# Five rounds of message passing: the row scaling one group ahead, and two pick buffers

### What is the reference?

```python
h = relu(layernorm(x)); x = x + segsum(h[src], dst)                                  # hop 0
h = relu(layernorm(x))                                                               # hop 1, the relation hop
x = x + segsum((einsum('ni,rio->rno', h, W)[etype, src] + h_bias) * att, dst) + h @ loop_w
h = relu(layernorm(x))                                                               # hops 2 and 3
for _ in range(2): h = segsum(norm[:, None] * h[row], col)        # with self loops; norm from edge_weight
x = x + elu(h @ W2.T + b2)
h = relu(layernorm(x))                                                               # hop 4
x = x + ci * segsum(sigmoid(edge_attr @ ps_w.T) * (h * cj)[src], dst)
```

### Which lines change?

In the relation hop ScalarE scales the rows of group s+1 right behind its copy and store of the sum of group s, ahead of the quad copies of s+1; the rows of group 0 are scaled ahead of the loop. `pick` has two buffers, so VectorE may fill the picks of group n once the sum of group n-2 is done, where it waited for n-1. The loops are cut differently (the number of groups and blocks of each hop stays). Two waits are added in `general_hop`, a branch that this data does not take.

```diff
-PHASES = [[(17, 20, 6)], [(3, 5, 2), (61, 10, 2)], [(15, 15, 4), (1, 15, 4)], [(15, 15, 4), (1, 15, 4)], [(39, 10, 2)]]
+PHASES = [[(17, 20, 6)], [(1, 15, 6), (60, 10, 2), (1, 10, 2)], [(7, 30, 8), (1, 30, 8)], [(7, 30, 8), (1, 30, 8)], [(39, 10, 2)]]
...
-        pick = sb("pick", [P, K, WIN])
+        pick = sb("pick", [P, 2, K, WIN])
...
                 with act.If(fast == 1):
+                    if h == 1:
+                        scale(0, G, 0, 0)
                     for n, g, k, g0, k0 in phases(h):
...
-                                if h == 1:
-                                    scale(i, g, g0 + s, s % U)
                                 evacuate(h, i, g, g0 + s, s)
+                                if h == 1 and (n > 1 or g0 + s + 1 < G):
+                                    scale(i, g, g0 + s + 1, (s + 1) % U)
                                 if h == 1 and s % U == 0:
                                     gates(i, g // U, g0 // U + s // U)
...
-                    nc.tensor.matmul(acc[s % 2][0:WIN, 0:W], pick[:, k, :], rows[:, slot, k, 0:W],
+                    nc.tensor.matmul(acc[s % 2][0:WIN, 0:W], pick[:, n % 2, k, :], rows[:, slot, k, 0:W],
...
             def picks(h, i, g, n, slot):
                 at = (FIRST[h] + n) * K
-                dve.wait_ge(group_done, i * g + (BEFORE[h] + n + U))
+                dve.wait_ge(group_done, i * g + (BEFORE[h] + n + U - 1))
...
-                        last = nc.vector.tensor_scalar(pick[:, k, :], iota_row[:, 0:WIN], off[:, col], None,
+                        last = nc.vector.tensor_scalar(pick[:, n % 2, k, :], iota_row[:, 0:WIN], off[:, col], None,
                                                        ALU.is_equal)
...
             def general_hop(h):
                 q = general[h]
+                dve.wait_ge(table_ready, h + 1)
+                if h == 3:
+                    dve.wait_ge(rec_stored, 16 * (CH + 1 + CHG // 4))
```

More of the change, by code:

```diff
@@ L1102, in picks @@
                     if weighted[h]:
-                        last = nc.vector.tensor_scalar(pick[:, k, :], iota_row[:, 0:WIN], off[:, col], weight[:, col],
+                        last = nc.vector.tensor_scalar(pick[:, n % 2, k, :], iota_row[:, 0:WIN], off[:, col], weight[:, col],
                                                        ALU.is_equal, ALU.mult)
                     else:
-                        last = nc.vector.tensor_scalar(pick[:, k, :], iota_row[:, 0:WIN], off[:, col], None,
+                        last = nc.vector.tensor_scalar(pick[:, n % 2, k, :], iota_row[:, 0:WIN], off[:, col], None,
                                                        ALU.is_equal)
```

### What does the profiler show before the change?

The page is one execution under the profiler, slowest core; times in us unless marked ns, Lnnn a source line. Parts: engine busy times, 40 slices in busy tenths (PEclk is TensorE's granted clock), DMA queues, the critical chain, the costliest instruction groups (busy, mean ns, idle before and its releaser), DMA issues.

```text
span 13401.7 us, 334834 instructions
## 1 busy us (share of the span) xinstructions
PE 9790.3 (73%) x100358; PEld 8079.5 (60%) x100358; DVE 7958.9 (59%) x33887; ACT 3692.1 (28%) x10786; POOL 9056.4 (68%) x9275
## 2 busy tenths in 40 slices
PE   0888888786666666666666577776777668888887
PEld 0566666455555555555555466665676656666665
DVE  3677777566666667666666522222222267777776
ACT  0434434223333333333333200000000022222222
POOL 1677777336666666666666477776777647777776
PEclk9999999667777767777777788888888879999999
DMA  6211111244444444444444688888888811111112
GB/s 168 51 35 35 35 35 35 69 131 132 132 135 135 135 135 135 135 135 133 135 135 131 210 303 309 307 307 285 303 305 310 276 27 31 31 31 31 31 31 46
DMA packets 1141554, 1845.14 MB, mean 138 GB/s; under 512 B 514330, under 2 KB 726423, under 8 KB 1104455
## 3 DMA queue, kind: packets, MB, share of 16 engines
q1 hardware_dynamic: 427962, 1350.65, 27.7%
q0 software_dynamic: 297312, 309.50, 12.1%
q10 hardware_dynamic: 415136, 170.98, 5.3%
HBM read 1324.27 MB, written 542.05 MB: 139 GB/s over the span
## 4 chain that ended last, share of the span: by engine, by line
POOL 39%; PE 22%; issue 18%; ACT 6%; DMA 5%; ACTq 4%; DVE 4%; POOLq 1%; SPq 1%; DVEq 0%
POOL rows L551 39%; PE bank L848 12%; PE bank L815 5%; ACT rows L643 4%; DMA agg<-summed 3%; DMA rows<-table,idx_now 2%; PE bank L819 1%; PE bank L788 1%; PE bank L825 1%; ACT wide L663 1%; ACTq L650 1%; DVE attr L1048 1%; ACTq L653 1%; DMA wide<-agg 1%; ACTq L643 1%
## 5 line engine op out<-in xcount | busy, mean ns | idle before, releaser
L551 POOL DMA_INDIRECT rows<-table,idx_now x9175 | 8972.6, 978 | 4018.8 <-issue 3358.9
L848 PE MATMUL bank<-hot 128*128 128x196 f32 (+1 forms) x16448 | 4199.0, 395 | 395.1 <-ACT wide L663 271.2
L825 PE MATMUL bank<-wide,hs 128*64 128x64 f32 (+1 forms) x60368 | 3479.3, 262 | 385.1 <-issue 197.5
L848 PEld LDWEIGHTS bank<-hot 128*128 128x128 f32 (+1 forms) x16448 | 3098.2, 217 | 803.2 <-DVE hot L1132 300.1
L825 PEld LDWEIGHTS bank<-wide,hs 128*64 128x64 f32 x60368 | 2958.1, 147 | 872.6 <-issue 661.5
L663 ACT COPY wide<-bank 128x392 f32<-128x392 f32 x4928 | 2346.0, 486 | 3906.6 <-PE bank L848 3722.2
L815 PE MATMUL bank<-rows,pick 128*64 128x64 f32 (+1 forms) x18350 | 1609.6, 241 | 2222.6 <-DMA rows<-table,idx_now 1109.5
L815 PEld LDWEIGHTS bank<-rows,pick 128*64 128x64 f32 x18350 | 1380.1, 153 | 2671.5 <-ACT rows L643 1338.5
L1132 DVE TENSOR_SCALAR hot<-iota_row,rec 128x196 f32<-128x196 f32 x6592 | 2665.3, 404 | 0.0
L1131 DVE TENSOR_SCALAR hot<-iota_row,rec 128x128 f32<-128x128 f32 x6592 | 1868.7, 283 | 34.0 <-issue 17.9
L1110 DVE COPY idx_now<-idx_all 128x5 int32 x1835 | 330.4, 180 | 2512.1 <-DMA rows<-table,idx_now 2510.8
(11 more groups left out here) (144 smaller groups left out, 1680.2 us busy)
## 6 DMA issues: line engine op xcount, KB each, us to landing
wide<-a_dram SPq DMA_DIRECT2D x896, 896.0 KB
a_dram<-wide SPq DMA_DIRECT2D x128, 1792.0 KB
a_dram<-wide SPq DMA_DIRECT2D x128, 1344.0 KB
rows<-table,idx_now POOLq DMA_INDIRECT x9175
attr<-in_edge_attr ACTq DMA_DIRECT2D x126, 800.0 KB, 5.4
table<-wide SPq DMA_DIRECT2D x49, 512.0 KB, 3.2
agg<-summed ACTq DMA_DIRECT2D x1210, 16.0 KB
table<-hs SPq DMA_DIRECT2D x4, 3136.0 KB, 8.8
```

Source lines behind the costliest of these rows:

```text
L551: pool.indirect_dma_start(out=rows[:, slot, k, 0:D], out_offset=None, in_=table[h], in_offset=bass.IndirectOffsetOnAxis(ap=idx_now[:, slot ...
L825: return nc.tensor.matmul(d_acc[b][half, 0:cols], hs[:, c, :], block_c, start=(c < 2), stop=(c >= NC - 2))
L848: last = nc.tensor.matmul(build[j % 2][:, t * KEYS:(t + 1) * KEYS], hot_of[:, j % RING, t, 0:P], hot_of[:, j % RING, t, P:P + KEYS], start ...
```

### How fast was the old version?

| quantity | value |
|---|---|
| median of three runs | 13407.23 us (13406.89 to 13416.06) |
| profiled execution: time / span | 13403.84 us / 13401.7 us |
| PE busy | 9790.3 us (73%) |
| DVE busy | 7958.9 us (59%) |
| ACT busy | 3692.1 us (28%) |
| POOL busy | 9056.4 us (68%) |
| chain that ended last, by engine | POOL 39%, PE 22%, issue 18%, ACT 6%, DMA 5%, ACTq 4%, DVE 4% |
| 3020 to 7560 us (relation hop): PE, DVE, ACT, POOL busy | 3121.63, 3141.99, 1793.15, 3079.79 us of 4540 |
| 3020 to 7560 us: granted TensorE clock, DMA share | 0.71, 0.45 |

### Faster or slower?

Run time went down by 3.6%.

The changed kernel takes 12930.28 us (12924.99 to 12936.11, four runs) against 13407.26 us before: a ratio of 0.9644, 95% interval 0.9629 to 0.9658, or 477 us less. The profiled execution took 12927.25 us with a span of 12925.6 us.

What follows compares the result with a forecast made beforehand. The prediction took the relation hop to be bound by the ScalarE-TensorE loop, GpSimd close below; about 310 us from the new order plus some 60 from the second pick buffer, together 370, gave 13,040 us, between 12,870 and 13,270.

Steps and rivals of the forecast that it cites:

- ceiling of 590: Relation hop: GpSimd's wait for TensorE, 0.95 us in each of 625 groups, about 590 us, is the most to win.
- first step: Relation hop: bound by the loop between ScalarE and TensorE, with GpSimd close below, 6.56 of 7.51 us a group.
- The step that the other hops would not move: Other hops: already at GpSimd's pace, so neither they nor their regrouped loops should change in time.
- second step: Relation hop: scaling ahead of the copies lets the third copy fall behind the sum, 0.5 us a group, about 310 us.
- third step: Relation hop: second pick buffer starts VectorE's one-hots earlier, winning a quarter of TensorE's 255 us wait, some 60 us.
- The way in which it could have ended slower: Relation hop: rows landing late in a third of groups hold ScalarE at the scaling; about 13,490 us, chance of slower 0.07.

### Why was the prediction right, and where its terms were off?

The forecast was 13,040 us, a gain of 370 within a ceiling of 590; the measured time is 12,930, a gain of 477.

The main cause is the order on ScalarE. With the scaling moved ahead and one pick buffer kept the kernel took 12,873.23 us, 536 less than before; with the second pick buffer and the scaling in its old place it took 13,395.22, 14 less (both with the regrouped loops). With both, TensorE's wait for the scaling ahead of its sums fell from 1101.3 us to 0.1, GpSimd's wait for TensorE from 600.3 to 29.8, and the relation hop from 7.53 to 6.79 us a group.

The prediction's first step, that the loop of ScalarE and TensorE bounds the relation hop with GpSimd close below, held: the new order won 536 of the 590 us of that ceiling, and gathering four blocks of five in the changed kernel took another 112 us off, so by then GpSimd set the pace. The step that the other hops would not move held within 1.3 us.

The second step was the worth of the new order: 0.5 us a group, because the scaling only changes places with the copies and just the third copy drops out of the row; 310 us. The mechanism was right: in groups of three quads at a granted clock of 1.00 the sum came 2.79 us behind the issue of the store where it had come 3.41 us behind it (medians), so 0.62 us. But the term was mis-sized, 310 us for a measured 536, for it took every group to be like the one shown. That one ran at the full clock (2.4 GHz), with the four matmuls of a quad in 0.90 us; over the whole hop a quad's four kept TensorE busy for 1.21 us (2473.4 us for 8147 matmuls), with the granted clock at 0.72, and only 60 of 485 groups of three quads were wholly at the full clock between store and sum. After the change 243 of 487 were, and the clock of the hop was 0.83; the term had nothing for that. Over all groups the mean from store to sum fell from 4.64 to 3.60 us.

What a higher clock is worth without the order was measured: extra matmuls in TensorE's wait for the scaling raised the clock of the kernel before to 0.90 and took 244 us off, to 13,165. So the clock alone does not make the gain: at 0.90 that kernel was still 235 us slower than the changed one at 0.83. What the order is worth at a clock that is no higher was measured too: with extra matmuls and the scaling ahead and one pick buffer the kernel took 12,861 us at 0.87, another 304 us off (one run each), close to the 310 forecast. That leaves some 230 of the 536 us for the clock that the order brought, if the two simply add. No run shows that they do: with the scaling already ahead, the extra matmuls raised the clock only from 0.84 to 0.87 and gave 12 us.

The Trainium skill says in "TensorE: Matmul & The Clock Gate", Part 1, that the full clock is not the default state and that activity releases the throttle. The trace agrees: part of TensorE's standing before each sum was filled with matmuls, and the granted clock of the hop rose from 0.72 to 0.90.

The third step, 60 us for the second pick buffer, was wrong in sign. Together with the regrouped loops it gave 14 us without the new order; beside the scaling ahead it cost 57 (12,930 against 12,873). It did free VectorE from waiting for a sum (606 to 19 us), and TensorE's matmuls waited 194 us for one-hots where they had waited 400 with one buffer. But by then GpSimd set the pace, and VectorE only went to stand at the landing of the rows (125 to 790 us). The cost shows as 56 us more in the gathers themselves; why they lengthen was not found.

So the total came out closer than its terms: the order gave 226 us more than the 310 forecast, the buffer 117 less than its 60, and the two errors cancelled in part. That much of the nearness is luck.

The way in which it could have ended slower did set in, in part: with the change ScalarE stands 452 us before rows that have not landed, 0.3 before, with the copies behind it. That came 107 times in 625 groups, where the prediction asked for a third of them. It shows in no wait of GpSimd, which has five slots: its wait for TensorE is 30 us in the whole hop. (The price of that case, 310 us less 230 won in the rest, does not come out of the prediction's own terms: two thirds of 310 or of 370 are 207 or 247, so about 13,470 to 13,510 us.)

### What carries over to other kernels?

When two engines hand work to and fro, look for a step that one engine does late in its turn although its inputs have long been there, and put it in the time in which the other is busy with something else; the gain ends where the next engine, here GpSimd with 6.7 us of gathers a group, takes over, so work out that floor first. When a wait on TensorE is removed, take the matmuls at the clock that the stretch had and ask what it will have after: here a filler, matmuls of no use that fit into the wait, took 244 us off by itself, half as much as the whole change, and next to nothing (12 us) once the wait was gone. A second buffer for an engine that is off the path may only move its wait; try it by itself and beside the rest.

### What did the runs show of the hardware?

Equal idle time and less busy time on TensorE is what a lifted clock looks like: 1463 and 1482 us of idle, 3246 and 2765 us of busy, for the same matmuls. It does not tell whether the clock is cause or effect; filling the wait in the kernel before told that a higher clock (0.90) wins time there by itself, 244 us.

A gather of GpSimd is longer while VectorE multiplies two tensors of SBUF. The timeline of the changed kernel shows one; columns: start us, duration us:

```profile
4702.68 1.83 DVE L1050 TENSOR_TENSOR attr<-attr,ps_b 128x1600 f32<-128x1600 f32 x1 [3.03 <-issue]
...
4703.11 2.22 POOL L551 DMA_INDIRECT rows<-table,idx_now  x1 [0.30 <-issue]
...
4705.63 0.94 POOL L551 DMA_INDIRECT rows<-table,idx_now  x1 [0.30 <-issue]
```

In the hop of the changed kernel, the 238 gathers that overlap such a product, counted from the rows of the timeline, take 1.45 us on average, against 0.94 for an undisturbed one; that is 120 us of the 339 by which all gathers of the hop exceed 0.945 us. The 124 gathers that overlap only the reduction that follows the product, which lasts as long (1.82 us) and reads one tensor, take 0.94. The Trainium skill says in "GPSIMD Engine Reference", Key points, that GpSimd shares its SBUF interfaces with VectorE and contends with instructions that have two SBUF inputs; the trace agrees. In the kernel before, the gathers outside such products exceed 0.945 us by 137 us, and 98 of these fall between 4 and 10 us behind the issue of a block's store by SyncE (63.4, 22.3 and 11.9 us in steps of 2 us); that this store is the cause was not tried.
